# Delta rule: place of the weights' loads, of the second half of the keys' projection and of the attention triangles

### What is the reference?

```python
qkv = einsum('btc,dc->btd', x, W_qkv); z = einsum('btc,dc->btd', x, W_z)
qkv_c = sum(xp[:, j:j+T, :] * conv_w[:, j] for j in range(4))   # xp: padded qkv
q, k = l2norm(q), l2norm(k)
for each token:                       # per head, state S is 128 x 128
    dv = b_t * (v_t - k_t @ S)
    S  = S * d_t + outer(k_t, dv)
    o  = q_t @ S
out = out * rsqrt(mean(out*out) + eps) * norm_w * silu(z)
y = einsum('btd,cd->btc', out, W_out)
```

### What was edited?

In Sync the loads of `wo_raw` and `wvz` move ahead of the stores of the inverses and of the blocks. In TensorE the second half of the keys' projection moves behind level t1, the first turn of the values behind x21 and xt. The product of level xt is cut from one of 64 x 64 per unit into two of 32 x 32, which lie in different column groups, and only the two blocks that are read are computed. In ScalarE the copies follow the new order. In GpSimd `scale_outputs` of the first iteration stands between the two first substitutions; later ones keep their order. In VectorE the first three taps of the keys move behind the copy of t1 and the turns of X, and at the end of an iteration both `attend` calls move behind `gate_z`, the second also behind `add_y`.

```diff
@@ -366,10 +366,6 @@
 
             return None if final and b + 1 >= B else after(hk, b, 1)
 
-        def odd(a):
-
-            return a.rearrange("p (n two b) -> p n two b", two=2, b=BLK)[:, :, 1, :]
-
         def units(a, n=P):
             return a.rearrange("p (u t) -> p u t", t=n)
 
@@ -446,17 +442,17 @@
                     sp.dma_start(wkq[:], ins["w_kq"][bass.ds(hk + 1, 1)].rearrange("a p h n -> p (a h) n")).then_inc(kq_loaded, 16)
                 if not final:
                     decay_rows(*after(hk, b, AHEAD + 1))
-                inverse = inverse_of(hk, b, final)
-                if inverse is not None:
-                    inverses_out(*inverse)
-                if keys is not None:
-                    blocks_out(*keys)
-                    blocks_in(*keys)
                 if b == 2 and not final:
                     sp.wait_ge(wo_ready, hk + 1)
                     sp.dma_start(wo_raw[:], ins["w_out"][bass.ds(hk + 1, 1)].rearrange("a p n -> p (a n)")).then_inc(wo_loaded, 16)
                     sp.wait_ge(vz_proj, (it + 2) * 4)
                     sp.dma_start(wvz[:], ins["w_vz"][bass.ds(hk + 1, 1)].rearrange("a p h n -> p (a h) n")).then_inc(vz_loaded, 16)
+                inverse = inverse_of(hk, b, final)
+                if inverse is not None:
+                    inverses_out(*inverse)
+                if keys is not None:
+                    blocks_out(*keys)
+                    blocks_in(*keys)
             iterations(sp, body)
 
         @block.tensor
@@ -563,7 +559,10 @@
                     pe.wait_ge(inits, INITS)
                     pe.wait_ge(t1_act, it + 1)
                     for u in range(U):
-                        last = nc.tensor.matmul(XTB[HALF:P, u * HALF:(u + 1) * HALF], T1[:, u, :], odd(XA[:, u, :]), start=True, stop=True)
+                        for n in (1, 0):
+                            here, right = slice(2 * n * BLK, (2 * n + 1) * BLK), slice((2 * n + 1) * BLK, (2 * n + 2) * BLK)
+                            last = nc.tensor.matmul(XTB[here, u * BLK:(u + 1) * BLK], T1[:, u, (1 - n) * BLK:(2 - n) * BLK], XA[:, u, right],
+                                                    start=True, stop=True)
                     last.then_inc(xt_ready, 1)
 
                 def level_t2(g):
@@ -633,18 +632,19 @@
                 done = min(it + AHEAD, ITERS) * 2 if final else (it + AHEAD) * 2
                 if keys is not None:
                     project_keys(0)
-                    project_keys(1)
                 pe.wait_ge(o_stored, it * CH + 1)
                 level_t1()
+                if keys is not None:
+                    project_keys(1)
                 pe.wait_ge(y_added, it * 2 + 2)
                 for n in range(CH):
                     last = nc.tensor.transpose(YB[:, n * P:(n + 1) * P], kq[b][:, 0, n * P:(n + 1) * P], ident[:])
                 last.then_inc(k_turned, 1)
-                pe.wait_ge(v_conv, it * 6 + 6)
-                turn_values(0, DSB)
                 pe.wait_ge(att_stored, done)
                 level_x21()
                 level_xt()
+                pe.wait_ge(v_conv, it * 6 + 6)
+                turn_values(0, DSB)
                 pe.wait_ge(k_stored, it + 1)
                 turn_values(1, YB)
                 level_t2(0)
@@ -805,15 +805,16 @@
                     fetch_gates(*keys, it)
                 if keys is not None:
                     copy_keys(*keys, 0)
-                    copy_keys(*keys, 1)
                 act.wait_ge(t1_ready, it + 1)
                 nc.scalar.activation(T1[3 * BLK:P, :, 0:BLK], units(T1B[3 * BLK:P, 0:U * BLK], BLK), ACT.Copy).then_inc(t1_act, 1)
+                if keys is not None:
+                    copy_keys(*keys, 1)
                 act.wait_ge(k_turned, it + 1)
                 nc.scalar.activation(flat(ktok[:]), YB[:], ACT.Copy).then_inc(k_stored, 1)
+                act.wait_ge(xt_ready, it + 1)
+                nc.scalar.activation(XTa[b % 2][HALF:3 * BLK, :, 3 * BLK:P], units(XTB[HALF:3 * BLK, 0:U * BLK], BLK), ACT.Copy).then_inc(xt_act, 1)
                 act.wait_ge(nk_ready, it + 1)
                 store_values(0)
-                act.wait_ge(xt_ready, it + 1)
-                nc.scalar.activation(XTa[b % 2][HALF:3 * BLK, :, 3 * BLK:P], units(XTB[HALF:3 * BLK], HALF)[:, :, BLK:HALF], ACT.Copy).then_inc(xt_act, 1)
                 store_values(1)
                 act.wait_ge(t2_ready, it * 2 + 2)
                 nc.scalar.activation(group(T2, 1)[HALF:P], units(TWO[1][HALF:P, 0:GU * HALF], HALF), ACT.Copy).then_inc(t2_stored[1], 1)
@@ -897,13 +898,13 @@
             for b in range(AHEAD):
                 mask_decays(0, b)
                 root_norms(0, b)
-            for b in range(2):
-                substitute(0, b)
+            substitute(0, 0)
+            scale_outputs(0)
+            substitute(0, 1)
 
             def body(hk, b, final):
                 it = number(hk, b)
                 keys = keys_of(hk, b, final)
-                scale_outputs(it)
                 if b == 1:
                     pool.wait_ge(wo_loaded, hk * 16 + 16)
                     pool.wait_ge(y_ready, it * 2)
@@ -914,8 +915,8 @@
                     substitute(*inverse_of(hk, b, final))
                 if keys is not None:
                     root_norms(*keys)
+                scale_outputs(it + 1)
             iterations(pool, body)
-            scale_outputs(ITERS)
 
         @block.vector
         def _(dve):
@@ -1092,17 +1093,17 @@
                             tap_values(*values, step)
 
                 mean_squares(it, before)
-                taps_of_keys(0, 1, 2)
                 XA = XTa[b % 2]
                 dve.wait_ge(t1_ready, it + 1)
                 nc.vector.tensor_copy(T1[BLK:HALF, :, BLK:HALF], units(T1B[BLK:HALF, 0:U * BLK], BLK)).then_inc(t1_dve, 1)
                 turn_block(X[0:BLK, :, 0:BLK], b, 0)
                 turn_block(X[BLK:HALF, :, BLK:HALF], b, 1)
+                taps_of_keys(0, 1, 2)
                 dve.wait_ge(x21_ready, it + 1)
                 nc.vector.tensor_copy(X[BLK:HALF, :, 0:BLK], units(X21B[BLK:HALF, 0:U * BLK], BLK)).then_inc(x21_stored, 1)
                 taps_of_keys(3, 4)
                 dve.wait_ge(xt_ready, it + 1)
-                nc.vector.tensor_copy(XA[0:BLK, :, BLK:HALF], units(XTB[3 * BLK:P], HALF)[:, :, 0:BLK]).then_inc(xt_dve, 1)
+                nc.vector.tensor_copy(XA[0:BLK, :, BLK:HALF], units(XTB[0:BLK, 0:U * BLK], BLK)).then_inc(xt_dve, 1)
                 dve.wait_ge(t2_ready, it * 2 + 1)
                 nc.vector.tensor_copy(group(T2, 0)[HALF:P], units(TWO[0][HALF:P, 0:GU * HALF], HALF)).then_inc(t2_stored[0], 1)
                 taps_of_keys(5)
@@ -1139,16 +1140,16 @@
                 taps_of_values(3, 4)
                 right_side(3)
                 taps_of_values(5)
-                if keys is not None:
-                    attend(keys, 0)
                 if values is not None:
                     gate_z(*values, 0)
+                if keys is not None:
+                    attend(keys, 0)
                 output(3)
-                if keys is not None:
-                    attend(keys, 1)
                 if values is not None:
                     gate_z(*values, 1)
                 add_y(it, before, 1)
+                if keys is not None:
+                    attend(keys, 1)
             iterations(dve, body)
             mean_squares(ITERS, B - 1)
             for e in range(HH):
```

More of the change, by code:

```diff
@@ L448, in body @@
                     decay_rows(*after(hk, b, AHEAD + 1))
+                if b == 2 and not final:
+                    sp.wait_ge(wo_ready, hk + 1)
+                    sp.dma_start(wo_raw[:], ins["w_out"][bass.ds(hk + 1, 1)].rearrange("a p n -> p (a n)")).then_inc(wo_loaded, 16)
+                    sp.wait_ge(vz_proj, (it + 2) * 4)
+                    sp.dma_start(wvz[:], ins["w_vz"][bass.ds(hk + 1, 1)].rearrange("a p h n -> p (a h) n")).then_inc(vz_loaded, 16)
                 inverse = inverse_of(hk, b, final)
@@ L454, in body @@
                     blocks_in(*keys)
[L455 to L459, removed]
             iterations(sp, body)
@@ L1141, in body @@
                 taps_of_values(5)
+                if values is not None:
+                    gate_z(*values, 0)
                 if keys is not None:
                     attend(keys, 0)
-                if values is not None:
-                    gate_z(*values, 0)
                 output(3)
-                if keys is not None:
-                    attend(keys, 1)
                 if values is not None:
```

### What does the profiler show before the change?

The page is one execution under the profiler, slowest core; times in us unless marked ns, Lnnn a source line. Parts: engine busy times, 40 slices in busy tenths (PEclk is TensorE's granted clock), DMA queues, the critical chain, the costliest instruction groups (busy, mean ns, idle before and its releaser), DMA issues. The chain is left out here.

```text
span 3178.0 us, 61670 instructions
## 1 busy us (share of the span) xinstructions
PE 2831.8 (89%) x17732; PEld 1826.7 (57%) x17732; DVE 2198.5 (69%) x5582; ACT 1399.1 (44%) x4007; POOL 1760.1 (55%) x4461
## 2 busy tenths in 40 slices
PE   4399999999999999999999999999828968999988
PEld 3266666666666666666666666666615534444345
DVE  4477878878788788878778888788573146666421
ACT  2245555555454554555555555555311102556611
POOL 1577777777777777777777777777302033330000
PEclk8699999999999999999999999999958978999989
DMA  2122122121221222121221211211020033211000
GB/s 65 29 57 59 38 63 54 43 62 44 55 57 48 51 52 56 41 60 54 50 60 39 63 54 44 62 44 47 10 68 32 0 97 91 76 54 39 2 1 26
DMA packets 265907, 154.80 MB, mean 49 GB/s; under 512 B 219488, under 2 KB 238944, under 8 KB 264672
## 3 DMA queue, kind: packets, MB, share of 16 engines
q1 hardware_dynamic: 264384, 149.60, 17.9%
q10 hardware_dynamic: 1152, 0.69, 0.1%
HBM read 116.52 MB, written 33.29 MB: 47 GB/s over the span
## 5 line engine op out<-in xcount | busy, mean ns | idle before, releaser
L885 POOL TENSOR_TENSOR gd_tmp<-gd_W,gd_dg 128x60 f32<-128x60 f32 (+24 forms) x1984 | 550.9, 278 | 309.2 <-DMA gd_dg<-lt_blocks 157.3
L888 POOL TENSOR_TENSOR gd_W<-gd_W,gd_tmp 128x60 f32<-128x60 f32 (+24 forms) x1984 | 565.7, 285 | 157.6 <-POOL gd_tmp L885 1.7
L481 PE MATMUL bank<-xnT,gd_wvz 128*128 128x512 f32 x1024 | 483.4, 595 | 19.0 <-DMA gd_wvz<-in_w_vz 16.0
L924 DVE SCALAR_TENSOR_TENSOR gd_cvv<-bank,gd_cw,gd_cvv 128x511 f32<-128x511 f32 (+2 forms) x384 | 284.6, 741 | 67.4 <-ACT gd_cvv L730 65.0
L924 DVE SCALAR_TENSOR_TENSOR gd_kq<-bank,gd_cw,gd_kq 128x511 f32<-128x511 f32 (+2 forms) x384 | 287.2, 748 | 36.0 <-ACT gd_kq L725 25.2
L469 PE MATMUL bank<-xnT,gd_wkq 128*128 128x512 f32 x512 | 251.2, 620 | 58.3 <-DVE gd_zs L947 33.6
L481 PEld LDWEIGHTS bank<-xnT,gd_wvz 128*128 128x128 f32 x1024 | 184.9, 191 | 153.2 <-issue 142.6
L1836 DVE TENSOR_REDUCE at_mx<-bank 128x1 f32<-128x512 f32 (+3 forms) x352 | 208.6, 637 | 79.9 <-PE bank L1612 69.2
L518 PE MATMUL bank<-gd_wo,gd_gated 128*128 128x256 f32 x1040 | 258.4, 382 | 1.7 <-DVE x L1010 0.9
L1711 ACT ACTIVATE at_prob<-bank 128x512 f32<-128x512 f32 x320 | 180.1, 596 | 111.5 <-PE bank L1628 61.0
L796 ACT ACTIVATE gd_qss<-bank,gd_gt 128x128 f32<-128x128 f32 x384 | 120.3, 364 | 233.9 <-PE bank L599 233.9
(11 more groups left out here) (211 smaller groups left out, 6136.3 us busy)
## 6 DMA issues: line engine op xcount, KB each, us to landing
gd_gm<-decay_rows SPq DMA_DIRECT2D x64, 512.0 KB, 3.7
gd_dg<-lt_blocks SPq DMA_DIRECT2D x256, 128.0 KB, 2.7
q_parts<-at_parts SPq DMA_DIRECT2D x24, 384.0 KB, 3.4
at_qp<-q_parts SPq DMA_DIRECT2D x8, 1152.0 KB
gd_wvz<-in_w_vz SPq DMA_DIRECT2D x16, 512.0 KB, 4.4
lt_blocks<-gd_Nt SPq DMA_DIRECT2D x256, 32.0 KB, 1.7
xt_blocks<-gd_W SPq DMA_DIRECT2D x256, 32.0 KB, 2.0
gd_XTa<-xt_blocks SPq DMA_DIRECT2D x256, 32.0 KB, 2.1
```

What stands on the lines that cost most here:

```text
L481: last = nc.tensor.matmul(PJ[m % 2][:], wvz[:, c, m * D:(m + 1) * D], xnT[:, c, b * T:(b + 1) * T], start=(c == 0), stop=(c == CK - 1))
L885: nc.gpsimd.tensor_tensor(part, W[:, 0:rows, s:s + 1].broadcast_to((P, rows, cols)), dg[:, s:s + 1, s + 1:].broadcast_to((P, rows, cols)), ...
L888: last = nc.gpsimd.tensor_tensor(W[:, 0:rows, s + 1:], W[:, 0:rows, s + 1:], part, ALU.add)
L924: return nc.vector.scalar_tensor_tensor(dst[:, s:], bank[:, 0:T - s], cw[b][:, n, k:k + 1], dst[:, s:], ALU.mult, ALU.add)
```

### How long did it take before?

| | |
|---|---|
| median of 3 runs | 3188.3 us (3185.08 to 3195.68) |
| profiled execution | 3179.76 us, span 3178.0 us |
| TensorE (PE) busy | 2831.8 us, 89% |
| VectorE (DVE) busy | 2198.5 us, 69% |
| GpSimd (POOL) busy | 1760.1 us, 55% |
| ScalarE (ACT) busy | 1399.1 us, 44% |
| mean granted TensorE clock | 0.955 |
| 1200 to 1350 us, within the delta rule | PE 141.87, DVE 121.74, POOL 112.69, ACT 76.99 us of 150; clock 1.00 |

### Faster or slower?

New time over old: 1.0074, so slower.

The changed kernel takes 3212.8 us (median of 4 runs, 3212.08 to 3215.48), the kernel before 3189.0 us in the same comparison: a ratio of 1.0074, with a 95% interval of 1.0056 to 1.0092. It is slower by 24 us, where 46 us less had been forecast. The profiled execution took 3212.29 us, its span was 3210.5 us, with a mean granted clock of 0.938 (0.955 before). That difference stands in every execution: 0.936 to 0.938 in the 4 runs of the changed kernel, 0.950 to 0.957 in the 29 runs of the kernel before that stand beside the experiments.

A forecast was written before the change was run, and what follows sets the result against it. The delta rule's loop, 64 iterations of some 33 us with TensorE all but full, was taken as the bound. Weights 16, start 5 and levels 25 made 46 us off 3188.3: 3142 us predicted, between 3108 and 3170.

The forecast's parts named there:

- only 0.3 us can be won there: At the x12 products, which wait for VectorE's copy of gd_T: 0.3 us an iteration, though TensorE alone could gain 0.9.
- The way to the other side that was named: VectorE's attend and taps delay the x21 copy; TensorE waits half a microsecond longer per iteration than saved: 3205 us; slower 0.04.
- The weights' load: Load of gd_wvz no longer stands behind stores and loads waiting for GpSimd's substitution: its wait of 16.0 us goes.
- loads and levels: gd_wvz's wait, 16 us, plus the delta rule's level products, 48 x 0.3 + 16 x 0.7 = 25 us.
- The start: First iteration: scaling ahead of the second substitution removes gd_O's 21.3 us wait, but turned blocks come later; 5 us kept.

### Why was the prediction wrong?

**The main cause: TensorE's clock.** The forecast was 46 us less; the kernel became 24 us slower, because TensorE fell to its half clock (1.2 GHz in place of 2.4) 36 times in the loop, 136.5 us together, where the kernel before fell 3 times, 10.2 us. Within a head such a spell of 3.41 us makes an iteration 1.5 to 1.7 us longer. A space is the time from one iteration's turn of the keys to the next one's. Over the 59 spaces that follow the first, the changed kernel needs 2015.5 us and the kernel before 1992.5, 23 more. Set against the spaces without a spell (the undisturbed ones) in the same place of a head, the disturbed ones are 50 us too long in the changed kernel and 3 in the kernel before. So at the full clock the sums would be about 1966 and 1989 us (an estimate from these numbers, which across a head's end rests on one undisturbed space of the changed kernel, 36.04 us, and in a variant with redundant products on nine, 36.0 us in the mean): 23 us gained by the change, 47 lost to the clock.

That the clock is the cause is shown by adding work. With one redundant turn of the values (0.55 us an iteration) ahead of the t2 products, where TensorE stood still for 0.5 us, the kernel took 3177.4 us, 35 us less than the changed one (28 of them in the 59 spaces), with 17 spells and with undisturbed iterations equal to 0.05 us. With a second redundant turn ahead of the x12 products there were 5 spells and the loop's sum fell by a further 12.5 us, while the whole time (3171.4 us) didn't measurably change. If the waits were the loss by themselves, filling them could have won nothing.

The Trainium skill, TensorE: Matmul & The Clock Gate, section "HAM oscillation — how this bites in real kernels", reckons the penalty as the time at the half rate times one minus the rate, so a half; by that, the 136.5 us cost 68 us (an estimate from the page). The trace agrees within a head, where 0.45 to 0.47 of the time was lost, and less so across a head's end, where it was 0.3 and most spells begin at the branch, where TensorE stands idle for some 2 us anyway. The same section tells of a kernel whose clock falls behind its waits for data, once in every tile; here gaps of 0.5 to 0.6 us for VectorE's copies, close together in a stretch of small products, were followed by a fall in 23 of the 46 iterations that have both.

**The step that failed: "only 0.3 us can be won there".** The prediction saw that VectorE's chain from the last output to the copy of gd_T would hold the x12 products, and priced the freed TensorE time as nothing won. In three of a head's four places its size was near: the undisturbed spaces fell from 33.03 to 32.77 and from 32.89 to 32.67 us, and in the first iteration of a head from 33.14 to 32.00. That is 23 us over the 59 spaces, where 25 were forecast for the whole loop (the two products of the forecast add up to 25.6). That the totals are so close is partly luck, as the first iterations won 1.1 us where 0.7 were forecast and the fourth place won nothing. But idle time on TensorE was taken to be free, and nothing was asked of the clock, although the mean granted clock of the loop before, 1.00, left only a fall as a possible change. That term, put at nothing, measured the 47 us above. The cut product, 0.5 us cheaper, became a gap: with it whole again in the new order the kernel took 3186.1 us, with 12 spells, and its undisturbed iterations were only 0.14 to 0.19 us longer. In the old order the same cut made each iteration 0.38 us shorter and the kernel 14 us faster (3173.5 us), with 8 spells.

**The way to the other side that was named** was that TensorE would wait for VectorE's x21 copy, half a microsecond more in each iteration than the change saves, and that the kernel would take 3205 us. The wait came (46 records, 24.3 us), and the time was near. But it is near by luck, as the mechanism was another: iterations with that wait and without a spell are shorter than before.

**The weights' load** was to give 16 us. Moved alone in the kernel before it gave 3169.3 us, 18.5 less, and its wait is gone in the changed kernel too. But there the gain does not show at the head's end, where the wait stood. With the loads alone moved, a space across a head's end without a spell takes 34.8 us; in the changed kernel, with the same loads, the only one takes 36.04, as long as the 36.0 us before. Over 14 branches that is 17 us (an estimate), for which the forecast had no term. Part of it is seen: with only half a projection ahead of them the t1 products stop after 14 of 32, for 0.47 us in that head and for up to 1.1 us in the kernels with redundant products, where behind a whole projection they run through. The rest was not taken apart. So even at the full clock the loop would gain some 23 us, and not the 41 forecast for loads and levels.

**The start** was to keep 5 us of a wait of 21.3 us. It lost instead: from the first t1 product to the second iteration's turn of the keys the changed kernel took 65.2 us, the kernel before 60.8, and the changed kernel with the scaling put back 59.0. The wait of 21.3 us is gone, but a new one of 26.1 us stands behind the second substitution. The masking of the decay rows came 31.7 us behind the first turn of the keys (175.46 and 143.79), and 28.3 us behind it with the scaling put back (168.09 and 139.77). The prediction named the turned blocks as what would wait; it missed that the decay rows wait in Sync's queue as well, and with them ScalarE. With the scaling put back the first iteration's space was 54.6 us, against 60.6. The ratio to the kernel before didn't change by that (1.0075 against 1.0074). Ahead of the first iteration, where the change does not act, the profile of the changed kernel is 5.5 us later than the one before (first t1 product at 139.21 and 133.70); two experiments with one and the same order up to there differ by 7 us in that place (first turn of the keys at 136.35 and 143.40), so this part belongs to the single execution.

**What stays open.** Which of the moves in the order opens the gap ahead of t2 the most (the taps behind the turns, the last attend behind the addition of y, or the second projection behind t1) wasn't tried apart. The fall at the loop's branch is more frequent too (12 of 14 against 3). There the changed kernel has idle times of 2.0 to 2.6 us ahead of half a projection, with the small t1 products behind it, where the kernel before has 2.0 to 2.4 us ahead of a whole one; that this order is the reason is argued, not shown.

### What carries over to other kernels?

Where TensorE is the bottleneck and runs at its full clock, look at the stretch with its smallest products before making it cheaper: time saved there that only turns into a wait for another engine can bring the clock down, and cost more than all that the change saves (here 47 us against 23, by the estimate above). Count the spells at the half clock in the trace before and after, and compare iterations without a spell apart from those with one; they may say opposite things. To test for it, put a redundant product into the gap: if the kernel gets faster with more work, it was the clock.

### What was unexpected?

- Gaps of 0.49 and 0.59 us sufficed to be followed by spells of 3.41 us at the half clock, some of 6.83 us. The kernel before waited 1.2 to 2.9 us for gd_wvz at 8 of its 14 branches, between full-size products, and showed no spell behind that; with the xt product cut in that kernel, 3 spells stood at the longest of these waits (2.5 to 3.3 us).
- Redundant 128 x 128 turns of 0.55 us an iteration took the spells from 36 to 17, and two of them to 5.
- Two 32 x 32 products per unit in different column groups (16 products, 32 passes) take 0.6 us, where one of 64 x 64 per unit (16 passes) took 1.15 us. In the old order 0.38 us of it reached the iteration, in the new one 0.14 to 0.19.
